# Own order positions for the tap-weight and sampling work on every engine, and the first band load issued one turn later

### Which function is being tuned?

```
x = x + attention(gn(x))        # 1x1 conv, scores over channels, softmax, 1024 pixels
x = x + dynamic_conv(gn(x))     # 1x1 convs; per-pixel 3x3 kernels made from a group-normed t
x = x + pruned_dw_pw(gn(x))     # depthwise 3x3, relu, prune; pointwise, relu, prune
x = x + deformable_conv(gn(x))  # offsets and mask from depthwise, layer norm, gelu, 1x1;
                                # 16 groups x 9 points sampled bilinearly, then a 1x1 conv
```

```
samp = (v00 * (1 - wx) + v01 * wx) * (1 - wy) + (v10 * (1 - wx) + v11 * wx) * wy
out  = einsum('hwpc,hwp->hwc', samp, mask)
```

### What was edited?

Each piece of the unit and sampling work gets a place of its own on each engine, in tables of numbers, in place of fixed distances. `BUILD_AT` and `SAMPLE_AT` now hold pairs: a unit on VectorE can be cut behind its second tap, and the two sampling passes have a place each. The load of the first band leaves `taps(n)` and becomes the first step of `sample(n)`, at place 1.924 of the next turn. No operation is added or taken away; the shift of the group norm stays on GpSimd as it is. The core of the diff:

```diff
-BUILD_AT = [STEP["gn0"] + 2.3] + [STEP["L0"] + i for i in (1, 2, 4, 6, 8, 11)] + [STEP["L1"] + 4.5, STEP["dyn"] + 0.2] \
...
-SUM_AT = [at + 1.6 for at in BUILD_AT[:9]] + [STEP["L2"] + 4.6, STEP["L2"] + 4.8, STEP["L2"] + 5.5, STEP["L2"] + 6.5, STEP["pw"] + 2.6,
...
-FIRST_BAND_AT = STEP["om"] + 6
...
+BAND_AT = [1.924, 20.961, 43.046, 56.015]
...
                 for u in range(UNITS):
-                    yield SUM_AT[u] + 0.4
+                    yield STORE_AT[u]
...
-                yield FIRST_BAND_AT
+
+            def sample(n):
+                yield BAND_AT[0]
                 for r in range(RING):
                     sp.wait_ge(s_w2[r], 16 * YB * ROWS_A_SLOT * (n + 1))
                 slot, uses = slot_of(n)
                 sp.wait_ge(s_imgw[slot], uses * 16 * TILES)
                 load_band(n, 0)
-
-            def sample(n):
-                slot, uses = slot_of(n)
                 for quarter in range(4):
-                    at = SAMPLE_AT[quarter]
-                    yield at - 1
+                    yield CHUNK_AT[quarter]
...
-                    yield EVICT_AT[quarter][1] + 0.5
                     if quarter < 3:
+                        yield BAND_AT[quarter + 1]
                         load_band(n, quarter + 1)
-                    yield RESULT_AT[quarter] + 0.5
+                    yield STORED_AT[quarter]
...
-                        yield (SAMPLE_AT, SECOND_AT)[part][quarter]
+                        yield SAMPLE_AT[quarter][part]
...
-                    yield BUILD_AT[u]
+                    yield BUILD_AT[u][0]
...
-                    for i in TAPS_NEAR[u][1:]:
+                    for step, i in enumerate(TAPS_NEAR[u][1:]):
+                        if step:
+                            yield BUILD_AT[u][1]
                         done = multiply(i, spare)
...
-                    yield SAMPLE_AT[quarter] + 0.5
+                    yield ONEHOT_AT[quarter]
...
-                    yield SUM_AT[u] + 0.2
+                    yield KEEP_AT[u]
```

More of the change, by code:

```diff
@@ L75 @@
 UNITS = 2 * D
-BUILD_AT = [STEP["gn0"] + 2.3] + [STEP["L0"] + i for i in (1, 2, 4, 6, 8, 11)] + [STEP["L1"] + 4.5, STEP["dyn"] + 0.2] \
-    + [STEP["L2"] + 3.5, STEP["L2"] + 4, STEP["L2"] + 4.5, STEP["L2"] + 5, STEP["pw"] + 1, STEP["L3"] + 3.5, STEP["L3"] + 6,
-       STEP["L3"] + 7, STEP["ln"] + 2]
-SUM_AT = [at + 1.6 for at in BUILD_AT[:9]] + [STEP["L2"] + 4.6, STEP["L2"] + 4.8, STEP["L2"] + 5.5, STEP["L2"] + 6.5, STEP["pw"] + 2.6,
-    STEP["L3"] + 5.1, STEP["L3"] + 7, STEP["L3"] + 8.2, STEP["ln"] + 3.6]
@@ L81 @@
 TAPS_NEAR = [[i for i in range(3) if abs(u % D - R - (i - 1)) <= REACH] for u in range(UNITS)]
 BUILT = list(accumulate(2 * len(near) - 1 + (u % D == 0) for u, near in enumerate(TAPS_NEAR)))
-SECOND_HATS_AT = STEP["dyn"] + 1
-FIRST_BAND_AT = STEP["om"] + 6
[L85 to L88, removed]
@@ L89 @@
-PROJECT_AT = [STEP["dyn"] + 1.5, STEP["L2"] + 5.5, STEP["L3"] + 5.6, STEP["om"] + 8.5]
-RESULT_AT = [STEP["dyn"] + 3.1, STEP["pw"], STEP["ln"] - 1, STEP["end"]]
+BUILD_AT = [(2.404, 2.529), (2.539, 3.184), (4.283, 5.047), (6.571, 7.31), (9.805, 11.41), (11.42, 11.43), (15.972, 18.559), (24.763, 28.485), (28.628, 28.731), (41.103, 41.123), (41.133, 41.143), (41.521, 41.899), (42.026, 42.68), (48.331, 48.714), (55.051, 55.061), (56.792, 56.895), (58.065, 58.085), (60.236, 62.112)]
+SUM_AT = [0.145, 4.19, 6.403, 9.391, 11.763, 12.304, 19.694, 26.758, 37.656, 42.274, 42.947, 44.644, 46.663, 50.762, 56.309, 57.411, 60.424, 63.061]
@@ new lines @@
+KEEP_AT = [2.481, 4.802, 5.901, 8.632, 10.817, 10.827, 18.717, 30.583, 37.959, 42.951, 43.188, 44.623, 48.429, 51.241, 57.005, 57.371, 61.201, 64.074]
+STORE_AT = [-6.09, 2.96, 4.646, 7.139, 8.951, 8.961, 19.557, 29.796, 39.505, 42.743, 42.98, 43.981, 46.644, 52.671, 57.39, 57.756, 61.09, 61.1]
+SECOND_HATS_AT = 35.165
+SAMPLE_AT = [(12.675, 18.357), (37.446, 38.233), (51.121, 53.373), (71.692, 75.936)]
+ONEHOT_AT = [17.937, 34.544, 55.466, 64.717]
+CHUNK_AT = [8.974, 33.795, 48.536, 62.162]
+EVICT_AT = [(14.677, 16.014), (38.61, 39.32), (52.705, 56.707), (68.405, 74.49)]
@@ L91 @@
+BAND_AT = [1.924, 20.961, 43.046, 56.015]
+PROJECT_AT = [22.833, 40.269, 56.694, 73.895]
+RESULT_AT = [23.35, 47.45, 58.26, 80.338]
+STORED_AT = [19.551, 39.583, 59.997, 69.883]
 POINTERS_AT, PLACES_AT, VALUES_AT, TURNED_AT, MIXED_AT = (STEP["L0"] + i for i in (1.5, 4.5, 8.5, 9.5, 11.5))
```

### What does the profiler show before the change?

The page is one execution under the profiler, slowest core; times in us unless marked ns, Lnnn a source line. Parts: engine busy times, 40 slices in busy tenths (PEclk is TensorE's granted clock), DMA queues, the critical chain, the costliest instruction groups (busy, mean ns, idle before and its releaser), DMA issues.

```text
span 5755.2 us, 53298 instructions
## 1 busy us (share of the span) xinstructions
PE 3724.8 (65%) x19572; PEld 2036.4 (35%) x19572; DVE 3914.6 (68%) x5203; ACT 1659.7 (29%) x2145; POOL 410.3 (7%) x293
## 2 busy tenths in 40 slices
PE   5475666667666676766666666676766666666553
PEld 2232333333333333433333333333433343343232
DVE  5476777667677775777767577776767767577741
ACT  1322423232232323323232232323223232232320
POOL 0000100000010000101000010000101000010000
PEclk9788788878888888887878888888887878888776
DMA  9315244352624436353452635436253452535463
GB/s 412 96 25 116 71 116 120 89 156 56 149 78 119 133 68 159 80 126 100 96 147 54 149 82 127 123 81 167 56 135 92 101 144 56 147 93 122 110 159 102
DMA packets 656870, 663.35 MB, mean 115 GB/s; under 512 B 476064, under 2 KB 557984, under 8 KB 652640
## 3 DMA queue, kind: packets, MB, share of 16 engines
q1 hardware_dynamic: 652624, 652.48, 44.0%
q0 software_dynamic: 3984, 7.45, 0.5%
HBM read 280.10 MB, written 275.78 MB: 97 GB/s over the span
## 4 chain that ended last, share of the span: by engine, by line
DVE 38%; PE 32%; ACT 10%; SPq 9%; issue 6%; POOL 3%; DMA 3%; DVEq 0%; ACTq 0%; POOLq 0%
PE ps L537 10%; DVE spread L1182 5%; DVE partial L1173 5%; SPq L447 4%; DVE work L912 4%; PE ps L652 4%; DVE work L903 3%; DVE spread L1173 3%; PE ps L673 3%; PE ps L605 3%; PE ps L628 2%; SPq L493 2%; SPq L435 2%; DVE stats L837 2%; PE ps L720 2%
## 5 line engine op out<-in xcount | busy, mean ns | idle before, releaser
L720 PE MATMUL ps<-spread,cst 128*128 128x448 f32 x576 | 341.9, 680 | 467.2 <-DVE spread L1182 258.6
L605 PE MATMUL ps<-work,w2x 128*128 128x512 f32 x1152 | 540.7, 607 | 117.0 <-DVE work L903 105.9
L1182 DVE TENSOR_TENSOR spread<-spread,partial 128x1344 f32<-128x1344 f32 x384 | 598.3, 1558 | 13.3
L1173 DVE TENSOR_TENSOR partial<-haty,hatx 128x1344 f32<-128x1344 f32 x384 | 596.4, 1553 | 5.5
L1173 DVE TENSOR_TENSOR spread<-haty,hatx 128x1344 f32<-128x1344 f32 x288 | 444.8, 1554 | 186.9 <-ACT qx L1324 111.8
L1407 ACT ACTIVATE partial<-spread 128x128 f32<-128x128 f32 x288 | 125.1, 434 | 1387.3 <-PE ps L722 1078.8
L1293 ACT ACTIVATE xp<-x,small 128x1024 f32<-128x1024 f32 x128 | 151.9, 1234 | 1159.6 <-POOL small L1448 1159.6
L745 PE MATMUL ps<-band,near 128*16 128x96 f32 (+1 forms) x8192 | 328.6, 336 | 224.5 <-ACT samp L1423 139.8
L903 DVE SCALAR_TENSOR_TENSOR work<-ps,cols,qx 128x512 f32<-128x512 f32 x576 | 406.6, 746 | 62.6 <-PE ps L605 51.7
L756 PE MATMUL ps<-samp,wout 128*128 128x256 f32 x1024 | 280.0, 422 | 209.3 <-ACT samp L1423 209.3
L537 PE MATMUL ps<-xp,wts 128*128 128x512 f32 x640 | 322.0, 650 | 84.4 <-ACT xp L1293 62.0
(11 more groups left out here) (242 smaller groups left out, 6011.8 us busy)
## 6 DMA issues: line engine op xcount, KB each, us to landing
band<-taps_dram SPq DMA_DIRECT2D x512, 384.0 KB
taps_dram<-partial SPq DMA_DIRECT2D x1280, 48.0 KB
work<-xp SPq DMA_DIRECT2D x384, 132.0 KB, 2.5
near<-img_dram SPq DMA_DIRECT2D x256, 128.0 KB
qx<-xp SPq DMA_DIRECT2D x192, 132.0 KB, 2.5
img_dram<-band SPq DMA_DIRECT2D x6, 4096.0 KB, 42.9
taps_dram<-band SPq DMA_DIRECT2D x6, 4096.0 KB, 87.2
om_now<-om SPq DMA_DIRECT2D x32, 576.0 KB, 8.3
```

The lines of the kernel that those rows point to most:

```text
L605: pe.matmul(bank(4 + i % 4), w2x[:, half, tap, :], tr[:, h * HALF:(h + 1) * HALF], start=True, stop=True).then_inc(s_w, 1)
L720: pe.matmul(bank(1, inner), ident, parts[:, 1, :], start=True, stop=False)
L1173: return build(vec.tensor_tensor(o, haty[:, :, 3 * i:3 * i + 3, :].rearrange("p e j a -> p j e a"), cells, ALU.mult))
L1182: done = build(vec.tensor_tensor(total, total, spare, ALU.add))
```

### What were the times without the change?

| | us |
|---|---|
| median of 3 runs | 5744.55 |
| lowest and highest | 5739.59, 5752.39 |
| the profiled execution | 5757.05 |
| its span, first to last instruction | 5755.2 |
| VectorE busy in it | 3914.6 (68%) |
| TensorE busy in it (its end modelled) | 3724.8 (65%) |
| ScalarE busy | 1659.7 (29%) |
| GpSimd busy | 410.3 (7%) |
| mean granted TensorE clock, share of full speed | 0.821 |

### What did the forecast say?

No engine was taken to bound the kernel, but a chain of short stages with waits. Terms sum to 24.8 us a turn, 347 in fourteen turns plus 5 in the first: 5393 us, range 5300 to 5590.

### Faster or slower?

The edit saved 6.1% of the run time.

| | before | after |
|---|---|---|
| median of the runs, us | 5747.83 (4 runs, 5739.59 to 5752.39) | 5394.48 (4 runs, 5391.6 to 5400.96) |
| ratio, with its 95% interval | | 0.9388 (0.9372 to 0.9405) |
| profiled execution, span, us | 5755.2 | 5399.1 |
| mean granted TensorE clock | 0.821 | 0.854 |

What follows compares the result with a forecast made beforehand.

Steps and rivals of the forecast that it cites:

- Term 1: Start of the turn: last sampling eviction goes before the count instead of behind it, saving 4.2 us a turn.
- Term 4: Dynamic kernel: projection and unit 8's sum no longer stand between its products, saving 3.8 us a turn.
- Term 5: Second depthwise stage: stores of rows 9 and 10 go ahead of quarter 2's band, saving 14.7 us a turn.
- Term 2: Attention: unit 6 split round it, gaining 4.8 us less up to 1.0 for a later maximum; 3.8 a turn.
- Term 3: Value projection: row 7's copy goes behind its last eviction, less time given back by unit 7; 1.3 us a turn.
- Term 6: Fourth norm: quarter 2's band, now behind two stores, delays a sampling pass and the group sums; costs 3.0 us.
- Term 7: Bands 0 and 3 now precede stores that rows 3 and 16 need: no cost; slack 2.1 us at row 16.
- The slower rival: Rows 13 and 16 each wait 20.5 us for stores behind bands, deciding from 13.9 each: 5925 us, chance 0.07.
- signs of being wrong: Store waits before rows 13, 16 or 3 (over 8 us), gather waits, band waits over 5, or turns over 335.
- signs of being right: Row 11's wait under 6 us, waits 4.80 and 3.30 gone, maximum to statistics 16 to 17, norms 53 to 58 apart.
- The gathers' rival: Far-point gathers land only with band 0, so VectorE stands 4.4 us: 20.4 a turn, 5454 us, chance 0.12.
- The end: Behind the last turn's last mask operation: no cost, as the last image's band waited for the last row anyway.

Runs made afterwards that it cites:

- e1: Changed kernel with the band of quarter 2 issued before the stores of units 9 and 10 again: 5533.35 us, ratio 0.9613.
- e2: Kernel before with one move alone, the band of quarter 2 issued behind the stores of units 9 and 10: 5588.46 us, ratio 0.9715.
- e3: Changed kernel with unit 6 whole again, all five operations behind the score maximum and its sum ahead of the attention products: 5488.1 us, ratio 0.9541.
- e7: Changed kernel with the far points' pointers between units 1 and 2 again and unit 5's sum behind the turned far values: 5380.2 us, ratio 0.9337.
- e6: Changed kernel with unit 7's three VectorE operations back ahead of the dynamic layer's statistics: 5376.98 us, ratio 0.934.
- e9: Changed kernel with quarter 3's band behind the stores of units 14 and 15, quarter 2's first sampling pass behind the group sums: 5311.08 us, ratio 0.923.
- e5: Changed kernel with the unit and sampling places of the kernel before in the last turn with units: 5378.95 us, ratio 0.9351.
- e4: Changed kernel with an image's first band load back at the end of the turn before: 5389.7 us, ratio 0.9362.

### Why was the prediction right, and where its steps were off?

- **Terms 1, 4 and 5** came within 0.3, 0.2 and 1.4 us. Term 5 is shown by e1 and e2. Terms 1 and 4 were not tried alone, but the first turn of before, in which nothing is sampled, took 17.9 and 48.4 us in their stretches, where its full turns took 21.8 and 52.6 and those of after take 17.9 and 48.6. VectorE's waits for TensorE before L903 fell from 51.7 us in 15 times to 5.5 in one.
- **Term 2** was 3.8, and 2.9 came. The cut did more than counted (6.3, e3 shows 5.9), but "The maximum itself comes up to 1.0 later" was 3.4: row 0's copy kept unit 2 (1.37, the pointers no longer stood between) and the sum of unit 5 kept the turned values (2.60, where it was 0.53). e7 takes both back.
- **Term 3** was 1.3, and 4.6 came: the largest miss of a turn. Its two parts were right in the trace: the relu starts 0.19 behind L890 where it came 3.7 behind the earlier trace rows, and from the statistics to L890 it takes 8.3 (2259.42 to 2267.75) where it took 6.3; e6 takes 1.8 of this back. What the step left out is the projection of quarter 0, moved ahead of the value projection. VectorE waits for it while GpSimd works, in e6 too, where unit 7 is back behind it, so the power and the shift take 0.9 instead of 2.8; and TensorE comes out of it with the full clock granted. In the stretch from the first product of the value projection to the statistics (before, then after; columns as in the earlier trace rows for TensorE alone):

```profile
2397.56:2402.83 5.27, 5.27 (x9) 0.72 0.00 0
```

```profile
2255.67:2259.42 3.75, 3.75 (x10) 1.00 0.58 124
```

  TensorE had been idle for 3.44 us before the first, which ran in part at the lower level of 1.2 GHz (0.72), and busy with the projection before the second, at 2.4 GHz throughout (1.00): 1.5 us. These two sizes are read from the traces; no run moved that projection alone.
- **Terms 6 and 7**: 1.7 of 3.0, and 0.7 of 0. Against the kernel before this was near. But term 7 held that the units moved up on VectorE "can't bring more than that here", than its slack of 2.1, and they do: in the first turn, where no band is loaded, the stretch up to L958 falls from 50.8 to 46.9, and in e9, where no copy of this stage waits behind the band, the full turn's falls from 52.6 to 47.8. In after the wait of row 16 eats this gain, so "nothing" hid some 5 us a turn.
- **The slower rival's** two waits are there, 9.20 before row 13 and 6.81 before row 16 instead of 20.5; the first is covered by the norm on VectorE and GpSimd, as "work of 10 to 20 us in front of them that hides a landing" had it, and the second costs what the units had gained. By the prediction's own list both were signs of being wrong, as was a wait of over 5 us for the band of quarter 2, which came in 4 of the 14 full turns. So the rival's mechanism was there, at less than the 13.9 us at each place that it needed. Of the signs of being right, the stretch from maximum to statistics came out shorter than named (14.8, not 16 to 17). The gathers' rival did not occur: the band's issue begins at 2189.58, the gathers are issued at 2192.73, and their reader runs 14.0 us later without a wait:

```profile
2189.58 6.62 SPq L437 DMA_DIRECT2D band<-taps_dram  x8
...
2192.73 1.03 POOL L1478 DMA_INDIRECT rs<-om_now,table_idx  x1 [14.09 <-DVE table_idx L1052]
...
2206.74 0.16 DVE L1071 TENSOR_TENSOR rs<-rs 128x2 f32<-128x2 f32 x1
```

- **The end** was put at nothing, and 12.7 came: this is the step that failed. That "the last image's band waited for the last row anyway" holds for before alone. In after the last row itself is copied 12.3 us later (196.1 behind the last L995, not 183.8); in e5 it comes at 183.3 again. And the band, now the first step of the next turn, stands behind the store of the last result of the image before. In e5 it starts 194.2 us behind the last L995, where before had 190.6:

```profile
5192.76 0.88 DVE L1202 SCALAR_TENSOR_TENSOR res<-ps,cols,res 128x256 f32<-128x256 f32 x2 [24.09 <-PE ps L757]
...
5193.66 0.41 SPq L517 DMA_DIRECT2D out<-res  x1
5194.24 6.42 SPq L437 DMA_DIRECT2D band<-taps_dram  x8
```

  That is as much as the 3.5 that e5 leaves, but not shown as their cause: in e4 the band starts 6.5 earlier than in after, the first of the last four results 5.9 and the last only 1.2, within the scatter of this stretch.
- **The total** came out within 2 us, and in part by luck. In a turn the surplus of term 3 (3.3) and the smaller cost of term 6 (1.3) more than paid for what terms 1, 2, 5 and 7 lacked; outside it the first turn's surplus and the 1.1 left in each of 14 turns paid for the end. Nor is the "own range of about 5310 to 5480" what the bounds of the terms give: added up they are 10.7 to 34.6 a turn, some 5595 to 5250 us.

### What carries over to other kernels?

Of transfers that share a queue, put those that an engine is waiting for ahead of bulk loads, and as many of them as the ring has slots; moving one alone moved the wait to the next slot here. An order tuned for the full turn can lose in a turn where part of the work is missing: look at that turn by itself. A tiny operation on GpSimd in the chain wants VectorE idle or on short work at that moment: look at what VectorE starts just ahead of it.

### What did the runs show of the hardware?

A GpSimd operation of 128 x 2 elements (the power of a norm) took 0.70 to 0.72 us beside an idle VectorE, 1.93 to 1.96 when it began just behind a 1.55 us product, and 4.74 when it began just behind one of 4.35 us, the same in each full turn within 0.01; begun 0.09 ahead of that product it took 0.74. The Trainium skill, "SBUF — State Buffer", section "Who interferes with whom", says that a VectorE instruction with two SBUF inputs contends with a GpSimd instruction that reads SBUF, that the ports they share are an exclusive lock, and that the order of issue decides which of the two blocks. By that rule the small operation should end behind the large one when it comes second, and not when it comes first; these runs agree (2326.56 + 4.74 = 2331.30, behind 2326.39 + 4.35 = 2330.74), and a wait that reverses the order was worth 61 us here.
